# Mixture projection entry: weight sums to VectorE, plain tiles weighed on ScalarE, half of the last normalisations moved into the first units

**Trace summary.** How to read it: one execution, slowest core, us unless ns; L and a number is a source line. 1 busy time by engine, 2 the same in 40 slices (tenths; PEclk the granted TensorE clock), 3 DMA queues, 4 the chain that set the end, 5 groups by cost and what they waited for, 6 DMA issues and landing times.

```text
span 4100.2 us, 69338 instructions; the slowest of 8 cores (4068.5 to 4100.2 us)
## 1 busy us (share of the span) xinstructions
PE 3883.4 (95%) x22061; PEld 2120.9 (52%) x22454; DVE 2691.3 (66%) x3573; ACT 1976.8 (48%) x3659; POOL 816.9 (20%) x623
## 2 busy tenths in 40 slices
PE   6998999999999999999999899999999997978887
PEld 2444444468888888744444344444444443434343
DVE  3354655547777776645564798969887896556774
ACT  2222222246766667622222477777777774223331
POOL 1000202110100000000002334334334331322223
PEclk9999999999999999999999999999999998999999
DMA  9467865253444436586676535353534344666774
GB/s 218 87 139 144 147 181 99 93 115 116 127 121 123 112 108 145 133 213 184 194 218 170 144 92 124 90 126 83 134 93 114 98 124 113 132 164 157 164 161 170
DMA packets 515363, 560.53 MB, mean 137 GB/s; under 512 B 152643, under 2 KB 425668, under 8 KB 505028
## 3 DMA queue, kind: packets, MB, share of 16 engines
q1 hardware_dynamic: 390388, 364.69, 30.7%
q0 software_dynamic: 109648, 128.47, 19.4%
q10 hardware_dynamic: 14976, 62.92, 4.7%
HBM read 474.23 MB, written 125.83 MB: 146 GB/s over the span
## 4 chain that ended last, share of the span: by engine, by line
PE 83%; DMA 8%; DVE 4%; issue 3%; ACT 1%; SPq 1%; POOL 0%; DVEq 0%; ACTq 0%; POOLq 0%
PE pW L1633 11%; PE pXa L1954 7%; PE pXb L1954 7%; PE pO L2423 6%; PE pQY L1027 5%; PE pFa L633 5%; PE pFb L633 5%; PE pQXb L1027 4%; PE pQXa L1027 4%; PE pYa L1954 4%; PE pQXc L1027 4%; PE pZ L1954 3%; PE pYb L1954 3%; PE pQZ L1027 3%; PE pGa L633 2%
## 5 line engine op out<-in xcount | busy, mean ns | idle before, releaser
L2423 PE MATMUL pO<-waoT,opr 128*128 128x512 bf16 x1995 | 485.1, 390 | 84.7 <-DVE a L2514 54.9
L2031 ACT ACTIVATE wst<-pXa,wrt 128x128 bf16<-128x128 f32 x564 | 372.9, 1033 | 173.9 <-PE pXa L1954 173.9
L1633 PE MATMUL pW<-ou,wop 128*128 128x512 bf16 x1996 | 446.7, 379 | 3.1 <-issue 0.5
L2031 ACT ACTIVATE wst<-pXb,wrt 128x128 bf16<-128x128 f32 x552 | 365.4, 1032 | 135.5 <-PE pXb L1954 135.5
L2423 PEld LDWEIGHTS pO<-waoT,opr 128*128 128x128 bf16 x2048 | 198.4, 100 | 322.2 <-issue 121.7
L1464 POOL TENSOR_TENSOR ysum<-ybf 128x1024 bf16<-128x1024 bf16 x93 | 202.0, 2172 | 676.4 <-PE pXa L1954 347.1
L1633 PEld LDWEIGHTS pW<-ou,wop 128*128 128x128 bf16 x2048 | 197.2, 98 | 260.7 <-issue 30.0
L1658 ACT ACTIVATE asq<-abuf 128x512 bf16<-128x512 f32 x128 | 80.5, 629 | 371.0 <-DVE abuf L1732 364.7
L1459 POOL TENSOR_TENSOR ysum<-ybf 128x1024 bf16<-128x1024 bf16 x93 | 215.3, 2315 | 37.0 <-DMA ybf<-ybf_s 37.0
L2084 DVE TENSOR_REDUCE accf<-wst 128x128 f32<-128x2048 bf16 x96 | 193.9, 2020 | 27.1 <-DVE wst L2078 27.1
L2578 ACT ACTIVATE asq<-a 128x512 bf16<-128x512 f32 x104 | 65.0, 628 | 294.5 <-DVE a L2514 292.9
(11 more groups left out here) (312 smaller groups left out, 8230.2 us busy)
## 6 DMA issues: line engine op xcount, KB each, us to landing
ybf<-ybf_s SPq DMA_DIRECT2D x96, 1024.0 KB, 6.4
xb<-xbf_s SPq DMA_DIRECT2D x46, 2048.0 KB, 8.6
xs<-x_fm SPq DMA_DIRECT2D x128, 256.0 KB, 6.0
y_s<-abuf SPq DMA_DIRECT2D x56, 512.0 KB, 10.2
a<-y_s POOLq DMA_DIRECT2D x52, 512.0 KB, 5.1
z_fm<-a ACTq DMA_DIRECT2D x52, 512.0 KB, 4.4
xbf_s<-xb SPq DMA_DIRECT2D x8, 2048.0 KB, 8.7
opst<-oprojh ACTq DMA_DIRECT2D x16, 1024.0 KB, 9.1
```

Source lines behind the costliest of these rows:

```text
L1633: mm = e.matmul(pW[:, n % 4, :], wop[:, k // 2, j, k % 2 * 128:k % 2 * 128 + 128], ou[c % 2][:, j, :], start=(j == 0), stop=(j == NCH - 1))
L2031: op = e.activation(dst[:, :, s0 + i], by_expert(src[:])[:, :, i], AF.Copy, scale=wrt[:, g, c + i:c + i + 1])
L2423: mm = e.matmul(pO2[:, n % 2, :], opr(ei)[:, k * 128:(k + 1) * 128], waoT(c)[:, ei, :], start=(ei == 0), stop=(ei == E - 1))
```

**Starting point.**

| | us |
|---|---|
| time, 3 runs | 4097.38, 4506.09, 4629.57 (median 4506.09) |
| the profiled execution's own time | 4102.02 |
| its span (slowest core) | 4100.2 |
| cores, spans | 4068.5 to 4100.2 |
| TensorE busy | 3883.4 (95%) |
| VectorE / ScalarE / GpSimd busy | 2691.3 / 1976.8 / 816.9 |
| chain that ended last | TensorE 83%, DMA 8%, VectorE 4%, issue 3% |

**Reference program.**

```python
x = layernorm(x + attn(x, wq, wk, wv, wu, wo))      # relu linear attention, then y = LN1(...)
# the rest works on y, 4096 tokens x 2048 features per core
logits = l2norm(y) @ l2norm(sim) - sigmoid(gates)   # 16 experts
w = softmax over the active experts of each token   # routing weights, n x 16
def mix(proj):                                      # for q, k and v
    pe = einsum('nc,ech->neh', y, proj)             # 2048 -> 16 experts x 128
    return einsum('ne,neh->nh', w, pe)
q, k, v = mix(q_proj), mix(k_proj), mix(v_proj)
# causal attention on q, k, v, output projection by expert, residual, LN2
```

**Modification.**

- The three weight sums of the first pass (`tset`) move from GpSimd, where they followed one another behind the last output block, to VectorE: one ahead of the last residual add, one ahead of the variance, one ahead of the routing steps.
- A plain tile is no longer weighted by VectorE with two multiplications of 512 columns but by ScalarE with eight activations (one for each expert, the routing weight as scale) into one of two staging buffers; VectorE only sums. The six tiles get PSUM banks in an order of four pairs, so that tile 2 doesn't wait for routing; tile 3 does now.
- Of the eight normalisations of chunk 7 four stay ahead of the mixing stage, one between two plain sums; the other four are done in units 0 to 3 of it, behind the sum `sum4`.
- The f32 stores of chunk 7 move from ScalarE's queue to SyncE's, one behind each load of y from load 4 to load 11 (`store_y`, unchanged itself, is moved out of `sp_wo`). The bf16 stores of the last four are issued by GpSimd in units 1 to 4, the weights of the second pass, one part a unit, in units 0 to 3.
- ScalarE starts the mixing stage without waiting for the last normalisation.

```diff
...
         top[0] += 1536
-        mu1 = at("mu1", [128, 512])
         musq1 = at("musq1", [128, 512])
         vb1 = at("vb1", [128, 512])
+        r128 = at("r128", [128, 512])
+        asq1 = at("asq1", [128, 5, 512], BF16, off=hi_off + 30720)
+        mu1 = at("mu1", [128, 512])
         rs1 = at("rs1", [128, 512])
-        r128 = at("r128", [128, 512])
-        asq1 = at("asq1", [128, 5, 512], BF16)
         assert top[0] <= top_off
...
         vtm_off = top[0]
-        wstage = at("wstage", [128, 128, 8], BF16, off=hi_off + 32768)
+        wstage = at("wstage", [128, 2, 128, 8], BF16, off=hi_off + 30720)
         vtm = at("vtm", [128, NT, 128], BF16, off=vtm_off)
...
             pass
+        with nc.psum_tensor("pPadE", [128, 3072], F32), \
+                nc.psum_tensor("pE3", [128, 1024], F32) as pE3:
+            pass
         with nc.psum_tensor("pPad", [128, 1024], F32), \
...
         pYY = [pYa, pYb]
-        pPE = [pE1, pE2, pE0]
+        pPE = [pE1, pE2, pE3, pE0, pE1, pE2]
         with nc.psum_tensor("pS", [128, 2, 1024], F32) as pS, \
...
-        def wait_abuf_stored(e):
+        def wait_abuf_stored(e, n=32):
             for i in range(5):
-                e.wait_ge(s_yst[i], 32 * ((32 - i + 4) // 5))
-                e.wait_ge(s_ybs[i], 32 * ((32 - i + 4) // 5))
+                e.wait_ge(s_yst[i], 32 * ((n - i + 4) // 5))
+                e.wait_ge(s_ybs[i], 32 * ((n - i + 4) // 5))
+
+        def store_yb(e, m):
+            c, p = m // 8, m % 8
+            e.wait_ge(s_ln, 2 * m + 2)
+            e.dma_start(
+                ybf_s[c][:, 2 * p:2 * p + 2, :],
+                abp(m)
+            ).then_inc(s_ybs[m // 2 % 5], 16)
         def po_wo(e):
-            def store_yb(m):
-                c, p = m // 8, m % 8
-                e.wait_ge(s_ln, 2 * m + 2)
-                e.dma_start(
-                    ybf_s[c][:, 2 * p:2 * p + 2, :],
-                    abp(m)
-                ).then_inc(s_ybs[m // 2 % 5], 16)
-
             e.wait_ge(s_vo, NU)
...
             for m in range(56):
-                store_yb(m)
-            e.wait_ge(s_wg, 128)
-            for g in range(2):
-                load_w_part(e, 1, g)
-            wait_w(e, 0)
-            t = tset[0]
-            e.tensor_tensor(t[:, 0, :, :], w_quarter(0, 0, 1),
-                            w_quarter(0, 0, 0), ALU.subtract
-                            ).then_inc(s_tp, 1)
-            e.wait_ge(s_tp, 1)
-            e.tensor_tensor(t[:, 1, :, :], w_quarter(0, 1, 1),
-                            t[:, 0, :, :], ALU.subtract).then_inc(s_tp, 1)
-            e.wait_ge(s_tp, 2)
-            e.tensor_tensor(t[:, 2, :, :], w_quarter(0, 1, 0),
-                            t[:, 1, :, :], ALU.subtract).then_inc(s_tp, 1)
+                store_yb(e, m)
             e.wait_ge(s_av, 128)
...
             sum3(e, 0)
-            for g in range(2, 4):
-                load_w_part(e, 1, g)
-            for m in range(56, 64):
-                store_yb(m)
+            for m in range(56, 60):
+                store_yb(e, m)
...
                             rexp(c - 1)
-            for m in range(56, 64):
-                p = m % 8
-                e.wait_ge(s_ln, 2 * m + 2)
-                e.dma_start(
-                    y32_s[7, p],
-                    abp(m)
-                ).then_inc(s_yst[m // 2 % 5], 16)
+            for t in range(2 * NPL):
+                plain_weigh(e, t)
+
+        def ln1_norm(e, p, g):
+            m = 8 * p + g
+            ab = abp(m)
+            if g == 0:
+                e.wait_ge(s_rt, 2 * p + 2)
+            e.tensor_tensor(
+                ab, ab, mu1[:].rearrange("p (o n) -> p o n", o=1)
+                .broadcast_to([128, 2, 512]),
+                ALU.subtract).then_inc(s_ln, 1)
+            e.wait_ge(s_ln, 2 * m + 1)
+            e.tensor_tensor(
+                ab, ab, rs1[:].rearrange("p (o n) -> p o n", o=1)
+                .broadcast_to([128, 2, 512]),
+                ALU.mult).then_inc(s_ln, 1)
...
-            def norm(p, g):
...
+            def first_weight_sum(k):
+                t = tset[0]
+                if k == 0:
+                    wait_w(e, 0)
+                    e.wait_ge(s_wg, 126)
+                    dst, a, b = t[:, 0], w_quarter(0, 0, 1), \
+                        w_quarter(0, 0, 0)
+                elif k == 1:
+                    e.wait_ge(s_tp, 1)
+                    dst, a, b = t[:, 1], w_quarter(0, 1, 1), t[:, 0]
+                else:
+                    e.wait_ge(s_tp, 2)
+                    dst, a, b = t[:, 2], w_quarter(0, 1, 0), t[:, 1]
+                e.tensor_tensor(dst, a, b, ALU.subtract
+                                ).then_inc(s_tp, 1)
...
                             route2(c - 1)
+            first_weight_sum(0)
             add_res(127)
             sums_copy(7)
+            first_weight_sum(1)
             variance(7)
             tokens(7)
+            first_weight_sum(2)
             route(7)
...
             route2(7)
-            for g in range(8):
-                norm(7, g)
-                if g % 2 == 1:
-                    plain_mix(e, g // 2)
+            for g in range(4):
+                ln1_norm(e, 7, g)
+                plain_sum(e, g)
...
             elif t == 2:
+                e.wait_ge(s_mm1, 16)
+                e.wait_ge(s_s2, 8)
+            elif t == 3:
                 e.wait_ge(s_vu, NVU * 7 + 7)
             wait_y(e, p)
-            if t >= 3:
-                e.wait_ge(s_pm, 2 * (t - 3) + 2)
+            if t >= 4:
+                e.wait_ge(s_pm, 2 * (t - 4) + 2)
             for j in range(NCH):
...
                     mm = e.matmul(
-                        pPE[t % 3][:, nn * 512:(nn + 1) * 512],
+                        pPE[t][:, nn * 512:(nn + 1) * 512],
                         ybf[p][:, j, tau * 128:(tau + 1) * 128],
...
-        def plain_mix(e, t):
+        def plain_weigh(e, t):
             e.wait_ge(s_pe, t + 1)
-            if t > 0:
-                e.wait_ge(s_pr, t)
+            if t == 0:
+                e.wait_ge(s_st, 32)
+            elif t > 1:
+                e.wait_ge(s_pr, t - 1)
             for hf in range(2):
-                e.tensor_tensor(
-                    wstage[:, :, 4 * hf:4 * hf + 4],
-                    by_expert(pPE[t % 3][:, hf * 512:hf * 512 + 512]),
-                    tok_w(t, 4 * hf), ALU.mult).then_inc(s_pm, 1)
+                src = by_expert(pPE[t][:, hf * 512:hf * 512 + 512])
+                for i in range(4):
+                    x = 4 * hf + i
+                    op = e.activation(wstage[:, t % 2, :, x], src[:, :, i],
+                                      AF.Copy, scale=wrt[:, t, x:x + 1])
+                op.then_inc(s_pm, 1)
+
+        def plain_sum(e, t):
             e.wait_ge(s_pm, 2 * t + 2)
...
                 acc[:, t, :].rearrange("p (b o) -> p b o", o=1),
-                wstage[:], axis=AX.X).then_inc(s_pr, 1)
+                wstage[:, t % 2], axis=AX.X).then_inc(s_pr, 1)
...
                 load_y(e, x)
+                if 4 <= x <= 11:
+                    store_y(e, x + 52)
                 if x >= 84:
...
                     if w == 0:
-                        e.wait_ge(s_mm1, 16)
-                        e.wait_ge(s_s2, 8)
+                        e.wait_ge(s_pm, 6)
                     if w >= 2:
...
                     elif w == 0:
-                        e.wait_ge(s_pm, 4 * NPL)
+                        e.wait_ge(s_pm, 4 * NPL - 2)
                     e.wait_ge(s_yp, 2 * KU + 2 * w + 1)
...
                         e.wait_ge(s_zm, MU + w)
+                    else:
+                        e.wait_ge(s_pm, 4 * NPL)
                     product(w, 2, ps, pZ, y_quarter(x, 0, 1),
...
-            e.wait_ge(s_ln, 128)
+            e.wait_ge(s_tt, 8)
             for w in range(NW + 1):
...
                     sum1(e, w + 1)
-                if 1 <= ps <= 4 and 1 <= x % 16 <= 4:
+                if 1 <= w <= 4:
+                    store_yb(e, 59 + w)
+                if w < 4:
+                    load_w_part(e, 1, w)
+                elif 1 <= ps <= 4 and 1 <= x % 16 <= 4:
                     if x % 16 == 1:
...
-            plain_mix(e, 4)
+            plain_sum(e, 4)
             e.wait_ge(s_yp, 2 * KU + 1)
             sum2(0)
-            plain_mix(e, 5)
+            plain_sum(e, 5)
             e.wait_ge(s_pe, 2 * NPL)
...
                     sum4(w)
+                if w < 4:
+                    ln1_norm(e, 7, 4 + w)
                 if w < NW and x // 16 < 5 and x % 16 >= 8:
...
                         if q == 1:
-                            wait_abuf_stored(e)
+                            wait_abuf_stored(e, 30)
                         else:
...
```

More of the change, by code:

```diff
@@ L1406, in build_program @@
         s_pr = sem("plain_tile_summed")
-        s_tp = sem("weight_sums_on_pool")
+        s_tp = sem("first_mix_weight_sums")
         s_r1 = sem("tile1_summed")
@@ L1536, in load_x_res, with store_y @@
             ).then_inc(s_res[n % 4], 16)
```

(20 more changed lines are left out.)

**Outcome.** About level: a run takes 0.42% less time than it did.

The change made the kernel slightly faster: 0.9958 of the time before, 95% interval 0.9943 to 0.9974, which on 4100 us is 17 us (11 to 23), well within 2%. The profiled execution took 4088.09 us beside 4102.02 before. In some executions the cores of a die are granted a lower clock for hundreds of microseconds; such executions are left out of every ratio here, and where one of them is the profiled one only stretches at full clock are read from it.

The account below looks back on a forecast made before the run. The entry was taken to reach the end about one for one, since the units behind run at TensorE's pace: 14 us less there, nothing counted for the units, from 4097 to 4102 us before to 4085 us, range 4066 to 4101.

Parts of the forecast that it names:

- Where the kernel is bound: Entry: TensorE waits three times, 4.41, 6.33 and 2.89 us, and loses some 2.5 us at reduced clock behind them.
- Routing held up by GpSimd: Entry: with the sums off GpSimd, routing ends some 10 us earlier, and tile 2 no longer needs it.
- Size of the gain at the entry: Entry: the first unit's fifth product ends near 2296.5 in place of 2310.5, 14 us less.
- The new wait for ScalarE: First unit: ScalarE weighs tile 5 until 2286.3, so TensorE waits about 4 us and pays half clock once more.
- The moved normalisations: Units 0 to 3: they cost VectorE 2.5 us each where it has over 4 us idle; nothing counted.
- strongest way to the other side: Units: norms collide with GpSimd's sums, stores delay y loads; 5 us a unit, four times, ending at about 4106 us.
- What the units pay: the step that missed: Units 0 to 3: nothing counted; the y stores share DMA with loads asked for two units ahead.
- The y stores' place in the queue of the loads: Units: stores delay the y loads in their queue; with the norms' collision, 5 us a unit, four times.

**Why the prediction was right, and where a step of it missed.**

The main cause of the measured gain (0.9958 of the time before), as far as the stages show it, is that the three 128x4096 weight sums left GpSimd. Beside them a 128x4 multiply in the routing chain took 7.41 us, without them 0.16, and everything behind routing came earlier. Moving the sums alone shortened the entry, from the first plain tile to the fifth product of the first Strassen unit, from 73.8 to 63.1 us (mean of eight cores); putting them back alone into the changed kernel lengthened it from 58.0 to 65.3. The whole change took 15.8 us off, so the sums are 7 to 11 us of it, depending on what else is there.

- **Where the kernel is bound.** The prediction said that TensorE's three waits at the entry (4.41 us for routing, 6.33 for VectorE to empty a tile, 2.89 for the weighting of another) and the half clock behind them are what can be won. Right: after the change tiles 1 to 5 run as 160 matmuls in 34.71 us with no wait, at a granted clock of 1.00, where three of the tiles had run at 0.89.
- **Routing held up by GpSimd.** The prediction said that with the sums off GpSimd routing would end some 10 us earlier. Right, and it was 12: the last routing instruction began 31.9 to 32.3 us behind the first matmul of plain tile 0 before, 19.7 us behind it on all eight cores after, and 30.4 to 31.4 with the sums alone put back. The trace before already tells which instructions are held up: while a 7.93 us sum ran on GpSimd (2249.87 to 2257.80 us), VectorE did a tensor_scalar in 0.17 and a reciprocal in 0.18 us, and then a multiply whose two inputs both lie in SBUF took 7.41. The next multiply, behind the sum, took 0.23; one of its inputs lies in PSUM. The Trainium skill ("SBUF — State Buffer", section "SBUF: two separate sides") says that VectorE and GpSimd share a pair of ports under an exclusive lock, which a VectorE instruction with two SBUF inputs takes too, and that the second to ask waits for the whole of the first instruction. The trace agrees, with these durations; its rows, in order of time:

```profile
2249.85 0.17 DVE L1781 TENSOR_SCALAR rtk<-rtk 128x4 f32<-128x4 f32 x1
2249.87 7.93 POOL L1503 TENSOR_TENSOR tset<-wset,tset 128x4096 bf16<-128x4096 bf16 x1
2250.13 0.18 DVE L1784 RECIPROCAL rtk<-rtk 128x4 f32<-128x4 f32 x1
2250.41 7.41 DVE L1786 TENSOR_TENSOR rtk<-rtk 128x4 f32<-128x4 f32 x1
2257.92 0.23 DVE L1789 TENSOR_TENSOR rt<-pX,rtk 128x64 f32<-128x64 f32 x1
```

- **Size of the gain at the entry.** Predicted 14 us, measured 15.8. Nearly all of the 1.8 us between them is a matter of one core: the prediction took its sum from core 4, where the first eight matmuls of tile 0 took 3.56 us at half clock, and carried that over to the kernel after. On the seven other cores before, and on all eight after, they took 1.90, 1.66 us less; those seven waited 6.1 us for routing, not 4.41, so the entry before was about as long on them (73.2 to 74.9 us, core 4 73.9).
- **The new wait for ScalarE.** The prediction said that ScalarE, still weighting the last plain tile, would keep TensorE waiting in the first unit: about 4 us and half clock once more. Measured: 4.05 us and then 3.48 us for eight matmuls in place of 1.89. That wait is the price of weighting tiles in eight activations, 4.82 us a tile against 1.28 us on VectorE: with the weighting back on VectorE and all else as changed the wait was 1.18 us and the entry 53.6 us, 4.4 less. The prediction had this cost in its sum but did not say that this part of the change lost time.
- **The moved normalisations.** Four of the eight were predicted to cost nothing in the units. Right: with all eight back at the entry the mixing stage took 1130.9 us, as with four in the units, and the entry was 1.9 us longer. They did collide with GpSimd's token sums, as the prediction's strongest way to the other side has it (3.14 us for a normalising instruction in place of 1.22), but that cost no time.
- **What the units pay: the step that missed.** The prediction counted nothing for units 0 to 3, on the ground that the loads of y are asked for two units ahead. The mixing stage got 4.8 us longer (1126.1 to 1130.9 us; up to 12 on one core). The median load of y took 7.1 to 9.5 us to land, by core, in place of 6.3 to 6.7 (on core 0 up to 16.5 in place of 9.9), and the chain behind the late ones (GpSimd's token sum, VectorE's sum, its weighting) made TensorE wait 2.4 to 7.8 us a core; on core 0 the granted clock was 0.91 around these waits. The prediction did not look at the second pass's weight loads, four of 1 MB, which the change had moved into those units. With them back ahead of the stage it took 1124.7 us, and the median y load 6.8 to 7.6 us. The y stores' place in the queue of the loads, which the prediction had named as a danger, is not it: from ScalarE's queue the same stores left the stage at 1130.2 us, and with the weight loads gone they cost no wait from the loads' own queue. The Trainium skill ("DMA: Bandwidth & Descriptors", section "Issuing engines are not separate DMA queues") says that transfers run on the same 16 engines whichever engine issued them; the run with the stores in ScalarE's queue agrees: on core 4 those loads took 7.3 us in the median and 15.5 at most, beside 7.1 and 14.4 with the stores in SyncE's.
- **The same cost by another way.** The weight loads' new place is not the only way to it. With the weight sums alone moved, and every load and store at its old place in the program, the mixing stage took 1130.4 us: one load of y took 34 to 36 us on each core (21 to 24 before), and TensorE waited 2.3 to 4.5 us for it. So a shorter entry, too, brings traffic closer to the first units. Of the kernels with the shorter entry only one was free of the cost, the one with the weight loads ahead of the stage and the f32 stores in the units; the part of the stores in that was not measured alone.

So 15.8 us won and 4.8 us given back leave 11.0 that these two stages show. The measured 17 us (11 to 23) include this. That single executions of 4082 to 4088 us came out at the forecast 4085 is in part luck: the sum behind the forecast was 14 us, the two stages gave 11.0, and some 6 us came from elsewhere, for which the prediction had no term. What those are stays open: the profiled executions also differ by 5.2 us ahead of the entry and 4.3 us in the output stage, where single cores differ by up to 22.5 us within one execution, and by a steadier 1.3 us behind the last output matmul, whose cause wasn't tried. What the four pairs of PSUM banks bring by themselves was not measured either. With the sums alone moved (entry 63.1 us), TensorE still waited for VectorE's weighting, 4.0 us between the tiles and 4.6 in the first unit; in the changed kernel with the weighting left on VectorE (entry 53.6 us) it waited nowhere between the tiles. These two kernels differ by 9.5 us, which belong to the banks, the halved normalisations and the order of the work together; how they divide is not shown.

The total is a poor judge of parts of this size. Moving the sums alone gave 0.9993 (0.9978 to 1.0008), in which the 10.7 us of the entry, less 4.3 us that the mixing stage gave back, can't be seen; the stage's own start and end times, on eight cores that agree within 1.7 us, show both.

**What to carry to other kernels.**

Before an engine's chain of small instructions is called slow, look for the long instruction of GpSimd that ran beside it: a 0.16 us multiply that shows 7.41 us is waiting, and the cure is to move GpSimd's work, here onto VectorE in 2.29 us each, in gaps that VectorE has anyway. When work is moved into a loop that is bound by TensorE, count the DMA bytes that move with it as well: four weight loads cost 6.2 us there, four normalisations nothing. When a stage ahead of such a loop gets shorter, ask the same of the transfers that it used to hide. An engine given work to relieve another must be free again at the moment the next stage first needs it; here ScalarE, with 4.82 us in hand, was not.

**What the runs showed of the hardware.**

- One 128x4 multiply of VectorE was held for 7.41 us by a GpSimd instruction that had begun 0.5 us before it, while single-input instructions just ahead of it ran in 0.17 and 0.18 us.
- It works the other way too: after the change, beside VectorE's normalisations at the entry GpSimd's token sum took 3.10 us in place of 2.12, and a normalising instruction beside a token sum 2.4 to 3.0 us in place of 1.2.
- A wait of TensorE of 4.05 us was followed by eight matmuls in 3.48 us (granted clock 0.89 over that stretch of 15 us), one of 1.18 us by eight in 1.89.
- Eight activations of 128x128 follow one another every 0.6 us (4.82 us for eight), while two multiplications of 128x512 on VectorE, for the same 1024 columns, took 1.28.
- A load of 1 MB that lands in 6.2 us at the quickest took up to 16.5 us where weight loads, stores and other loads kept the DMA engines busy 0.95 of the time (core 0 after the change), and 34 to 36 us, one load on each core, in the kernel with the sums alone moved.
